# Eight gated layers on eight cores: merged early transfers, 128-row mixing weights, key folds on array quarters, causal keys in the shared layer

## The chip, the cores and the metric

One Trainium2 chip, all 8 cores. Each core runs the same program on half a batch entry: 128 rows of one of 4 entries of 256 rows. Nothing is exchanged between cores. The time is the device time of the slowest core, in microseconds (us). Engines: TensorE (PE, its weight loads PEld), VectorE (DVE), ScalarE (ACT), GpSimd (POOL), SyncE (SP), which issues all transfers. All data is float32 except two small bfloat16 tables for the causal mask.

## The reference, cut to what matters

```python
# x (4, 256, 256), ctx (4, 256, 64); ln = layernorm; every g is a gate
x = x + tanh(g_xattn[0]) * graph(ctx, ln(x))      # sim = ctx Wq (ctx Wk)^T; keep the 76 largest of 256 in a row,
                                                  # sigmoid, average with its transpose, mix with ln(x) by gamma
x = x + tanh(g_ffn[0]) * moe(ln(x))               # 16 experts, 6 taken, SwiGLU width 176, and a shared one of 352
x = x + tanh(g_xattn[1]) * latent(ln(x), ctx)     # 16 heads; q = ln(x) Wq w_kc_q W_qr; k = rope(ctx) W_kr; v = rope(ctx)
x = x + tanh(g_ffn[1]) * ternary(ln(x))           # three matrices quantised to -1, 0, 1 by their mean |w|, width 704
x = x + tanh(g_xattn[2]) * shared(ln(x), ctx)     # 16 heads in 4 groups; keys and values are ctx itself
x = x + tanh(g_ffn[2]) * lora(ln(x))              # dense base and 8 low-rank experts, 2 taken
x = x + tanh(g_xattn[3]) * causal(ln(x), ctx)     # 16 heads of 16; k, v = ctx Wkv_expand; causal mask
x = x + tanh(g_ffn[3]) * adapter(ln(x))           # 8 relu adapters of rank 16, 2 taken
```

## The kernel before

A core keeps its 128 rows of x in one tile X (128 x 256). The eight layers follow each other, each with a norm: VectorE makes mean and variance, GpSimd the reciprocal root (`rstd`), VectorE the normalised rows XN, TensorE turns them (`turn`), ScalarE copies them to XT. Each engine's program is written out by hand; order between engines is by semaphores. The 8 PSUM banks are handed round by a list of fills (`all_fills`): TensorE waits in `begin` until the bank's last content was drained, a reader waits in `wait_filled`.

The front (0 to 32 us) does three things at once.
- The selection of the graph layer, on VectorE: per row 9 rounds of `max` and `match_replace` over two 128x256 score tiles, then a compare-and-multiply (AM). The gate products and the first normalise stand inside this loop, after rounds 1 and 2. The graph transposes (L1117) then give X its second part.
- The folding of the latent layer's weights, on TensorE with ScalarE copying every result out: `fold_keys` (L1006, W_kr times the rotated context kvT, heads in pairs on 64 columns each), `fold_mixed` (L1027, w_kc_q times W_qr, 192 deep, as two chunks of 96 rows), `fold_mix` (L1037, transposes), `fold_query` (L1047, times Wq), `fold_gather` (L1057, transposes), each four times. kvT is the rotated context, made by GpSimd (VV), transposed by TensorE (L1091) and copied by ScalarE (L408).
- The transfers, all issued by SyncE in one order: the start tile, x, gates, three rope tables, the identity, key weights (`wkr1`), then mixing weights and query weights by turns (`mix1` 0.59 MB each in 96 rows, `wq1` 0.52 MB), router, six of seven expert groups (1.57 MB, in 128 rows). Behind a wait for the last mixed fold: the two big matrices of the ternary layer (`w12`, `w3`), the last expert group, causal key and value weights, output weights.

The expert stage (32 to 68 us) is `up(g)` (L1141, gate and up products into two banks) and `down(g - 1)` (L1154) by turns for 7 groups. ScalarE makes tanh of the gate part, and after group 5 the sums of |w12| (L489); TensorE waits for these (`weight_means`, L1163) ahead of the last group. Then come the causal layer's key products (L1185, `k3`) and value products (L1190, `v3`), `weight_means` again, the first output fold (L1016) and the turn of the latent layer.

An attention layer (latent, shared, causal) is four items of four heads. `scores(n)` fills two banks, VectorE reduces maxima, ScalarE makes exponentials (L526), TensorE turns them (L1206), VectorE or ScalarE copies, then values, inverses and output. `keep_busy(count, bank)` (L1065) puts count products of ones times ones on TensorE, two instructions each; nothing reads them. In the shared layer the rows are padded (XNP) and turned at L1400; ScalarE then casts identity and mask to bfloat16. `turned` puts 4 fillers ahead of the first turn of the shared and the causal layer.

## Time and profile before

| | |
|---|---|
| median of 3 runs | 171.66 us (171.32 to 175.35) |
| profiled execution | 170.7 us |
| its spans, 8 cores | 165.0 to 168.9 us, slowest core 7 |
| TensorE busy, core 7 | 155.8 us, 92% of the span, 1278 products |
| weight loads | 125.2 us, 74% |
| VectorE busy | 96.1 us, 57% |
| ScalarE busy | 64.5 us, 38% |
| GpSimd busy | 13.9 us, 8% |
| moved by DMA | 23.24 MB |
| chain that ended last | TensorE 48%, DMA 24%, sync queue 9%, VectorE 9% |

The span runs from the first to the last instruction of a core; the device time has some 2 us more around it. Busy shares are means over stages with different limits. The chain that ended last is followed back from the last instruction, at each step to what released it.

### The profile page before, as it was taken

What the parts mean: (1) busy time and instruction counts of PE and PEld (TensorE: products, weight loads), DVE (VectorE), ACT (ScalarE), POOL (GpSimd) and SP (SyncE); (2) the same over time, 40 slices, a digit from 0 to 9 for tenths busy, and PEclk for the clock granted to TensorE, in tenths of its full rate; (3) what the DMA queues carried; (4) which work ended last, traced back from release to release, by engine and by line L of the source; (5) the groups of instructions that cost most, each with busy time, mean ns of one, the idle gap of its engine ahead of it and who ended that gap; (6) DMA issues with size and microseconds to landing.
All of it is one profiled execution on the core that took longest, in us unless ns stands there. A gap on an engine that the chain in (4) does not pass through costs nothing.

```text
span 168.9 us, 3324 instructions; the slowest of 8 cores (165.0 to 168.9 us)
## 1 busy us (share of the span) xinstructions
PE 155.8 (92%) x1278; PEld 125.2 (74%) x1278; DVE 96.1 (57%) x268; ACT 64.5 (38%) x181; POOL 13.9 (8%) x41
## 2 busy tenths in 40 slices
PE   7999898799999989999999998978999999899983
PEld 6886455789999979777676687965987777778671
DVE  0599953454523357438599744234787541788441
ACT  3253545321111084436883103114961022596020
POOL 2410004200000000120000010010000111210010
PEclk9999999999999999999999999997599999999997
DMA  3899999999999999994000000000000000000000
GB/s 70 154 233 273 273 322 367 315 341 343 341 324 335 342 255 390 265 340 159 4 0 0 6 0 0 0 0 4 0 0 4 0 0 0 6 0 4 0 2 31
DMA packets 6911, 23.24 MB, mean 138 GB/s; under 512 B 1048, under 2 KB 3312, under 8 KB 6128
## 3 DMA queue, kind: packets, MB, share of 16 engines
q1 hardware_dynamic: 6896, 23.03, 44.2%
q8 instruction: 10, 0.16, 0.4%
q14 instruction: 5, 0.04, 0.1%
HBM read 22.90 MB, written 0.13 MB: 136 GB/s over the span
## 4 chain that ended last, share of the span: by engine, by line
PE 48%; DMA 24%; SPq 9%; DVE 9%; issue 3%; ACT 2%; POOL 2%; DVEq 0%; ACTq 0%; POOLq 0%
DMA WE<-in_experts 16%; DMA arena<-in_wq 9%; PE PS L1206 5%; PE PS L1065 4%; PE PS L1227 4%; PE PS L1348 3%; SPq L315 3%; PE PS L1242 3%; SPq L317 3%; PE PS L1272 3%; PE PS L1286 2%; PE PS L1016 2%; PE PS L1275 2%; PE PS L1260 2%; PE PS L1222 2%
## 5 line engine op out<-in xcount | busy, mean ns | idle before, releaser
L1141 PE MATMUL PS<-XT,WE 128*128 128x128 f32 x200 | 23.8, 276 | 0.5 <-DMA WE<-in_experts 0.4
L1065 PE MATMUL PS<-ones 128*128 128x128 f32 x136 | 23.0, 307 | 1.1 <-DVE absum L658 1.1
L1141 PEld LDWEIGHTS PS<-XT,WE 128*128 128x128 f32 x200 | 23.2, 192 | 1.0 <-DMA WE<-in_experts 0.8
L1065 PEld LDWEIGHTS PS<-ones 128*128 128x128 f32 x136 | 19.8, 213 | 4.3 <-issue 3.0
L526 ACT ACTIVATE WE<-PS,NM,RS 128x256 f32<-128x256 f32 x32 | 17.6, 574 | 5.0 <-DVE NM L790 2.7
L1206 PE MATMUL PS<-ident,WE 128*128 128x128 f32 x96 | 14.0, 288 | 1.0 <-ACT WE L526 0.6
L796 DVE TENSOR_REDUCE NM<-PS 128x2 f32<-128x512 f32 x16 | 9.9, 682 | 7.5 <-PE PS L1227 7.5
L806 DVE COPY WE<-PS 128x512 f32<-128x512 f32 x20 | 12.9, 673 | 1.9 <-PE PS L1206 1.9
L1206 PEld LDWEIGHTS PS<-ident,WE 128*128 128x128 f32 x96 | 11.5, 148 | 2.6 <-ACT WE L526 1.0
L408 ACT ACTIVATE WE<-PS 128x512 f32<-128x512 f32 (+3 forms) x13 | 6.3, 495 | 17.7 <-PE PS L1206 7.9
L495 ACT ACTIVATE early<-PS 128x512 f32<-128x512 f32 (+2 forms) x7 | 3.9, 552 | 22.0 <-PE PS L1141 22.0
L760 DVE SCALAR_TENSOR_TENSOR gated<-early,PS 128x512 f32<-128x512 f32 (+2 forms) x7 | 4.4, 628 | 13.7 <-ACT early L495 9.7
L1154 PE MATMUL PS<-WE,early 128*128 128x256 f32 x50 | 11.9, 381 | 0.0
L352 POOL TENSOR_TENSOR RS<-MV,eps 128x1 f32<-128x1 f32 x8 | 1.7, 208 | 119.3 <-DVE MV L623 119.3
L1154 PEld LDWEIGHTS PS<-WE,early 128*128 128x128 f32 x50 | 9.0, 190 | 1.1
L526 ACT ACTIVATE WE<-PS,NM 128x256 f32<-128x256 f32 x16 | 7.3, 492 | 2.9 <-DVE NM L796 2.9
L1227 PE MATMUL PS<-arena,WE 32*128 32x256 f32 x64 | 7.5, 458 | 0.8 <-ACT WE L408 0.7
L788 DVE TENSOR_REDUCE NM<-PS 128x4 f32<-128x1024 f32 (+1 forms) x5 | 5.0, 1007 | 5.0 <-PE PS L1222 5.0
L1227 PEld LDWEIGHTS PS<-arena,WE 32*128 32x128 f32 x64 | 5.3, 211 | 2.3 <-issue 1.0
L408 ACT ACTIVATE XT<-PS 128x256 f32<-128x256 f32 x6 | 2.3, 383 | 12.1 <-PE PS L987 10.3
L526 ACT ACTIVATION_READ_ACCUMULATOR WE<-PS,NM,RS 128x1 f32 x32 | 6.8, 214 | 0.0
L693 DVE MAX8 g<-early 128x8 f32<-128x256 f32 x18 | 6.7, 416 | 0.1
(209 smaller groups left out, 263.7 us busy)
## 6 DMA issues: line engine op xcount, KB each, us to landing
WE<-in_experts SPq DMA_DIRECT2D x5, 1536.0 KB, 31.9
arena<-in_out SPq DMA_DIRECT2D x4, 640.0 KB, 19.0
arena<-in_mix SPq DMA_DIRECT2D x4, 576.0 KB, 10.8
arena<-in_wq SPq DMA_DIRECT2D x4, 512.0 KB, 15.5
arena<-in_w SPq DMA_DIRECT2D x1, 1408.0 KB, 31.2
WE<-in_experts SPq DMA_DIRECT2D x1, 1152.0 KB, 19.0
WE<-in_experts SPq DMA_DIRECT2D x1, 768.0 KB, 26.7
arena<-in_w3T SPq DMA_DIRECT2D x1, 640.0 KB, 31.2
```

The source lines that it names most:

```text
L315: sp.dma_start(w3[:, 0:full, :], a["w3T"][0:P * full, :].rearrange("(p c) d -> p c d", c=full)) \
L317: sp.dma_start(w3[0:H1 - full * P, full, :], a["w3T"][full * P:H1, :]).then_inc(mlp3_loaded, 16)
L408: last = act.activation(dst, src(PS[:, bank, :]), ACT.Copy)
L526: last = act.activation(PR[:, n, k * S:(k + 1) * S], PS[:, bank, i * S:(i + 1) * S], ACT.Exp, bias=NM[:, n, k:k + 1], scale=1.0 if phase = ...
L693: in_turn(dve.max(g8[:, i, :], work[:, i, :]))
L796: dve.tensor_reduce(NM[:, n, 2 * x:2 * x + 2], PS[:, bank, :].rearrange("p (i s) -> p i s", i=2), AX, ALU.max, negate=True).then_inc(raw_m ...
L806: dve.tensor_copy(by_pair(n, x), pair_in_bank(PS[:, bank, :])).then_inc(drained[bank], 1)
L1065: mm(PS[:, bank, 0:P], ones[:, :], ones[:, :], start=True, stop=True)
L1141: last = mm(PS[:, bank, f * P:(f + 1) * P], w[:, c, f * P:(f + 1) * P], XT[:, c, :], start=c == 0, stop=c == 1)
L1154: last = mm(PS[:, bank, 0:D], H[:, g % 2, f * P:(f + 1) * P], E_d[g][:, f, :], start=c0 + f == 0, stop=c0 + f == CH0 - 1)
L1206: last = pe.transpose(PS[:, bank, (2 * t + i) * P:(2 * t + i + 1) * P], PR[:, n, at:at + P], ident[:, :])
L1227: last = mm(at, (q3 if causal else XTP)[rows, j, :], keys, start=not causal, stop=not causal or i == 1, tile_position=(PAD * a, 0))
```

## The change

- Early transfers merged: x and gates are one transfer (`first`), rope tables, identity and router weights another (`tables`), issued second. The rotated context is made ahead of the first rstd on GpSimd; kvT is made twice, on rows 0 to 63 and 64 to 127, by products with the identity.
- Mixing weights in 128 rows: depth 192 is cut into 128 and 64; the 64-deep parts of two heads lie in the two row halves. `fold_mixed` puts its result in two banks.
- `fold_keys` makes two groups a call, on four quarters of the array; called twice, not four times. The order of folds, banks and ScalarE's copies changes; the graph transposes stand behind the last query fold.
- Selection: the gate factors are made by ScalarE and GpSimd, normalise and the first add stand behind the compare-and-multiply.
- GpSimd clears XNP and wq_pad only after the second normalised rows (`xn_ready` 2).
- The last expert group is issued with the others, ahead of `w12`.
- `k3` and `v3` leave the end of the expert stage: `k3` 0 stands ahead of the shared turn, `k3` 1 and `v3` behind the second scores of the shared layer. `fold_out(0)` stands ahead of the means.
- The bfloat16 casts go to the latent layer. Fillers: 10 to 2, 4 to 3, two more between mixed folds, 6 and 2 around the expert turn in place of 1, 1; 2 behind the shared turn; 2 in place of 4 ahead of the first turned item of the shared layer.

```diff
@@ fills
-    folds = ["keys0", "mixed0", "keys1", "mix0", "mixed1", "query0", ...]
+    folds = [(0, "keys0"), (1, "keys1"), (3, "mixed0"), (7, "mixed1"), (0, "mix0"),
+             (1, "query0"), (0, "mix1"), (3, "mixed2"), (1, "gather0"), (0, "query1"), (1, "mix2"),
+             (6, "keys2"), (7, "keys3"), (0, "gather1"), (3, "mixed3"), (1, "query2"), (6, "mix3"),
+             (1, "gather2"), (7, "query3")]
@@ sync
-            sp.dma_start(X[:, :], a["x"]).then_inc(first_loaded, 16)
-            sp.dma_start(gates[:, :], a["gates"]).then_inc(first_loaded, 16)
-            for dst, name in ((ctxN, "ctxN"), (ctxNs, "ctxNs"), (ropeN, "ropeN")):
-                sp.dma_start(dst, a[name]).then_inc(rope_loaded, 16)
-            sp.dma_start(ident[:, :], a["ident"]).then_inc(ident_loaded, 16)
+            sp.dma_start(tables[:, :], a["tables"]).then_inc(tables_loaded, 16)
+            sp.dma_start(first[:, :], a["first"]).then_inc(first_loaded, 16)
-            for g in range(NG - 1):
+            for g in range(NG):
                 experts(g)
...
-            experts(NG - 1)
@@ gpsimd
             wait_filled(pool, "fold", "query", 3)
+            pool.wait_ge(xn_ready, 2)
             pool.memset(XNP, 0.0)
@@ vector, in the loop of rounds
-                if r == 1:
-                    gate_products()
-                if r == 2:
-                    normalise(counted=True)
-                    dve.wait_ge(xn_ready, 1)
-                    link(dve.scalar_tensor_tensor(X[:, :], XN[:, :], CA[:, 0:1], X[:, :], ALU.mult, ALU.add))
@@ vector, behind AM
+            normalise(counted=True)
+            dve.wait_ge(products_ready, 1)
+            dve.wait_ge(xn_ready, 1)
+            link(dve.scalar_tensor_tensor(X[:, :], XN[:, :], CA[:, 0:1], X[:, :], ALU.mult, ALU.add))
@@ tensor
-            def fold_keys(n):
+            def fold_keys(m):
+                banks = [begin("fold", "keys", 2 * m + half) for half in range(2)]
                 for h in range(4):
-                    rows, at = DC * (h % 2), (h // 2) * S
-                    last = mm(PS[rows:rows + DC, bank, at:at + S], wkr1[:, 4 * n + h, :], kvT[:, :],
-                              start=True, stop=True)
+                    for half in range(2):
+                        k, rows, at = slice(DC * half, DC * half + DC), DC * (h % 2), (h // 2) * S
+                        last = mm(PS[rows:rows + DC, banks[half], at:at + S], wkr1[k, 4 * m + h, :], kvT[k, :],
+                                  start=True, stop=True)
...
@@ fold_mixed
-                for c in range(2):
-                    for h in range(4):
-                        rows, at = DC * (h % 2), (h // 2) * P
-                        last = mm(PS[rows:rows + DC, bank, at:at + P], wqr1[n][:, c, h * DC:(h + 1) * DC],
-                                  wkq1T[n][:, c, h * P:(h + 1) * P], start=c == 0 and h < 2, stop=c == 1,
-                                  skip_group_check=True)
+                out = [PS[DC * (h % 2):DC * (h % 2) + DC, bank - 1 + h // 2, 0:P] for h in range(4)]
+                for h in range(4):
+                    mm(out[h], wqr1[n][:, h, :], wkq1T[n][:, h, :], start=True, stop=False, skip_group_check=True)
+                for h in (0, 2, 1, 3):
+                    k = slice(DC * (h // 2), DC * (h // 2) + DC)
+                    last = mm(out[h], wqr1[n][k, 4 + h % 2, :], wkq1T[n][k, 4 + h % 2, :], start=False, stop=True,
+                              skip_group_check=True)
@@ the order of TensorE's front
-            keep_busy(10, 6)
+            keep_busy(2, 6)
...
+            fold_mix(3)
+            fold_gather(2)
+            fold_query(3)
             for i in range(2):
                 wait_drained(pe, "sim", i)
             bank = begin("graph", 0)
...
-            fold_mix(3)
-            fold_gather(2)
-            keep_busy(1, 5)
-            fold_query(3)
+            fold_gather(3)
+            keep_busy(6, 5)
             turn("moe")
-            fold_gather(3)
-            keep_busy(1, 5)
+            keep_busy(2, 5)
@@ attention of the shared layer
                 scores(phase, 1)
+                if phase == "shared":
+                    causal_keys(1)
+                    causal_values()
@@ ahead of the shared turn, and behind it
             centred("wb", wb_2)
+            causal_keys(0)
...
+            keep_busy(2, 4)
             wait_drained(pe, "shared", "turn", 0)
```

## Rows read from the trace of the kernel before

**Rows 1.** Spans of cores and their mean granted clock.
```profile
core 4: 165.9 us, clock 0.997
...
core 7: 168.9 us, clock 0.974
```

**Rows 2.** Page, 40 slices of the span: TensorE clock and DMA share in tenths.
```profile
PEclk9999999999999999999999999997599999999997
DMA  3899999999999999994000000000000000000000
```

**Rows 3.** Windows, core 7: busy per engine (instructions), clock, DMA share, GB/s.
```profile
16.00:20.00 4.00, 3.74 (x36) 2.34 (x38) 4.00 (x19) 2.40 (x5) 0.00 (x0) 1.00 1.02 273
...
45.00:50.00 5.00, 5.00 (x41) 4.82 (x40) 1.97 (x3) 0.60 (x1) 0.00 (x0) 1.00 1.01 338
```

**Rows 4.** Timeline, core 7, the fold: start us, us, engine, line, instruction, wait.
```profile
4.28 0.48 SPq L291 DMA_DIRECT2D arena<-in_wkr  x1
...
9.85 0.36 ACT L408 ACTIVATE kvT<-PS 64x256 f32<-64x256 f32 x1
...
10.55 1.08 PE L1006 MATMUL PS<-kvT,arena 64*64 64x256 f32 x8
...
12.42 1.09 PE L1027 MATMUL PS<-arena 96*64 96x128 f32 x16
...
21.53 1.08 PE L1047 MATMUL PS<-arena,PM 128*64 128x256 f32 x8 [1.19 <-DMA arena<-in_wq]
...
26.40 0.44 PE L1117 MATMUL PS<-ident,early 128*128 128x128 f32 x2
```

**Rows 5.** Timeline, core 7, from graph to experts.
```profile
29.14 1.56 DVE L631 TENSOR_SCALAR XN<-X,MV,RS 128x256 f32<-128x256 f32 x1 [1.03 <-POOL RS L353]
29.59 0.96 POOL L381 MEMSET arena<- 128x1024 f32 x1
...
30.75 0.44 PE L964 MATMUL PS<-ident,XN 128*128 128x128 f32 x2 [1.69 <-DVE XN L631]
...
32.15 2.92 PE L1141 MATMUL PS<-XT,WE 128*128 128x128 f32 x24
```

**Rows 6.** Timeline, core 7, the expert stage.
```profile
35.48 3.65 PEld L1141 LDWEIGHTS PS<-XT,WE 128*128 128x128 f32 x32 [0.28 <-DMA WE<-in_experts]
...
59.44 1.48 ACT L489 ACTIVATE less<-arena 128x1536 f32<-128x1536 f32 x1
...
62.67 0.38 PE L1163 MATMUL PS<-absum,ones 128*128 128x2 f32 x2 [0.24 <-ACT less L489]
...
63.49 2.05 PE L1141 MATMUL PS<-XT,WE 128*128 128x128 f32 x16 [0.44 <-DMA WE<-in_experts]
```

**Rows 7.** Timeline, core 7, from experts to the latent layer.
```profile
68.07 1.99 PE L1185 MATMUL PS<-start,wk 64*128 64x256 f32 x8
...
69.45 0.38 DVE L645 TENSOR_SCALAR XN<-X,MV 128x256 f32<-128x256 f32 x1
...
71.16 1.08 PE L1016 MATMUL PS<-arena 128*64 128x256 f32 x8
...
72.18 0.44 PE L964 MATMUL PS<-ident,XN 128*128 128x128 f32 x2
```

**Rows 8.** Timeline, core 5, start of the shared layer.
```profile
112.79 0.66 PE L1400 MATMUL PS<-ident,arena 128*128 128x128 f32 x4 [0.98 <-DVE arena L641]
...
114.14 2.00 PE L1227 MATMUL PS<-arena,WE 32*128 32x256 f32 x24 [0.69 <-ACT WE L408]
...
116.06 1.16 PE L1065 MATMUL PS<-ones 128*128 128x128 f32 x8
```

**Rows 9.** Windows around the clock's fall: core 7, then core 5.
```profile
112.40:115.80 3.40, 1.74 (x17) 1.10 (x19) 1.07 (x3) 1.89 (x5) 0.73 (x2) 0.99 0.00 0
115.80:122.60 6.80, 6.80 (x40) 5.58 (x32) 4.47 (x9) 5.20 (x24) 0.00 (x0) 0.50 0.01 2
...
112.40:115.80 3.40, 2.32 (x28) 1.94 (x28) 1.42 (x4) 1.46 (x5) 0.00 (x0) 1.00 0.02 5
```

More of the change, by code:

```diff
@@ L50 @@
 PAD = 32
+FIRST_TURN = {"shared": 2, "causal": 4}
 LAYER = {"latent": 0, "shared": 1, "causal": 2}
@@ L70, in all_fills @@
     order = [(4, ("qk", 0)), (5, ("sim", 0)), (4, ("sim", 1)), (3, ("kr", 0))]
-    folds = ["keys0", "mixed0", "keys1", "mix0", "mixed1", "query0", "mix1", "keys2", "gather0", "mixed2", "query1",
-             "mix2", "keys3", "gather1", "mixed3", "query2", "mix3", "gather2", "query3"]
-    order += [((0, 1, 2, 7, 3)[k % 5], ("fold", name[:-1], int(name[-1]))) for k, name in enumerate(folds)]
-    order += [(6, ("graph", 0)), (3, ("moe", "turn", 0)), (6, ("fold", "gather", 3)), (7, ("moe", "router", 0))]
+    folds = [(0, "keys0"), (1, "keys1"), (3, "mixed0"), (7, "mixed1"), (0, "mix0"),
+             (1, "query0"), (0, "mix1"), (3, "mixed2"), (1, "gather0"), (0, "query1"), (1, "mix2"),
+             (6, "keys2"), (7, "keys3"), (0, "gather1"), (3, "mixed3"), (1, "query2"), (6, "mix3"),
+             (1, "gather2"), (7, "query3")]
+    order += [(bank, ("fold", name[:-1], int(name[-1]))) for bank, name in folds]
+    order += [(4, ("graph", 0)), (0, ("fold", "gather", 3)), (3, ("moe", "turn", 0)), (7, ("moe", "router", 0))]
     for g in range(NG):
@@ L82, in all_fills @@
             order += [(7, ("abs", 0))]
-    order += [(2, ("k3", 0)), (3, ("v3", 0)), (0, ("k3", 1)), (5, ("abs", 1)), (1, ("fold", "out", 0)),
-              (7, ("latent", "turn", 0)), (6, ("latent", "q", 0)), (7, ("latent", "q", 1))]
+    order += [(1, ("fold", "out", 0)), (5, ("abs", 1)), (7, ("latent", "turn", 0)), (6, ("latent", "q", 0)),
+              (7, ("latent", "q", 1))]
     order += attention_fills("latent")
@@ L87, in all_fills @@
     order += [(k, ("ternary", "up", k)) for k in range(3)] + [(3, ("ternary", "y", 0))]
-    order += [(0, ("centred", "wb", 0)), (7, ("shared", "turn", 0))] + attention_fills("shared")
+    order += [(0, ("centred", "wb", 0)), (6, ("k3", 0)), (7, ("shared", "turn", 0)), (5, ("k3", 1)), (4, ("v3", 0))]
+    order += attention_fills("shared")
     order += [(7, ("lora", "turn", 0)), (6, ("lora", "down", 0)), (3, ("centred", "dr", 0)),
@@ L999, in centred @@
                 end(last, "centred", what, 0)
[L1001 to L1003 removed]
+            def fold_keys(m):
+                banks = [begin("fold", "keys", 2 * m + half) for half in range(2)]
                 for h in range(4):
[L1005 to L1008 removed]
+                    for half in range(2):
+                        k, rows, at = slice(DC * half, DC * half + DC), DC * (h % 2), (h // 2) * S
+                        last = mm(PS[rows:rows + DC, banks[half], at:at + S], wkr1[k, 4 * m + h, :], kvT[k, :],
+                                  start=True, stop=True)
+                        if h == 3:
+                            end(last, "fold", "keys", 2 * m + half)
             def fold_out(n):
@@ L1187, in _, with causal_values @@
                 end(last, "k3", k)
-            bank = begin("v3", 0)
-            for t in range(2):
-                last = mm(PS[:, bank, t * D:(t + 1) * D], ctxT[:, t * P:(t + 1) * P], wv_3[:, :], start=True, stop=True)
-            end(last, "v3", 0)
-            weight_means(1, 2, 3)
-            fold_out(0)
+            def causal_values():
+                bank = begin("v3", 0)
+                for t in range(2):
+                    last = mm(PS[:, bank, t * D:(t + 1) * D], ctxT[:, t * P:(t + 1) * P], wv_3[:, :],
+                              start=True, stop=True)
+                end(last, "v3", 0)
             def turned(phase, n):
```

157 lines of the change are left out of this document (84 added, 73 removed).

## The prediction

> **What bounds the kernel now.** I read the table of cores first. Core 7 ends last, 3.0 us after core 4, at a lower mean clock [rows 1]. The slice row of the clock then says where: two slices at 7 and 5 tenths, some 114 to 122 us in, on the slowest core [rows 2]; the windows of that stretch put it at 1.2 GHz from 115.8 to 122.6 us [rows 9], while core 4 has a mean of 0.997 over its whole span [rows 1]. So the time is set by a core that pays about 3 us for a fall of the clock, on top of a program that costs 166 us.
>
> The second reading is of the DMA row: full from slice 2 to slice 17, then empty [rows 2]. The weights stream for the first half, but at two rates: 273 GB/s while the mixing weights go, 338 GB/s under the expert weights, both at a DMA share of 1.0 [rows 3]. TensorE is nearly never idle after 32 us, so in what follows a microsecond of its program is a microsecond of the span unless a row shows a wait beside it. Before 32 us it waits for weights and for VectorE's chain [rows 4, 5].
>
> **The front: fold and selection.** I follow TensorE from the first key fold at 10.55 us to the graph transposes at 26.40 us [rows 4]: 15.85 us.
> Where it starts: the fold needs kvT, which ScalarE copies at 9.85 us because it stands in ScalarE's order behind the tanh and the copy of the selection, not because of its own input [rows 4]. Merged transfers bring the rotated context earlier, but ScalarE's order is unchanged, so I keep 10.5 us and give the merging no gain at this place. Selection: five small gate products and the first normalise with its add leave the loop, so the edges are ready earlier; but VectorE then waits for the graph transposes on TensorE, which stand later in the program, and waited for them before. Cost and gain: nothing, TensorE's order covers it. Three small copies added to ScalarE end before the scores are filled.
> - Key folds: four calls of 1.08 us become two. In each, eight products lie on four quarters of the array (64 rows by 64 columns). The row before has four products on two column halves [rows 4]. If four quarters run at once, a call still takes 1.08: -2.16. If only two at once, it takes twice that: 0. I take the first; the trace of before has row strips and column strips overlapping, not both, and the shared scores do 12 products in 2.00 us on four row strips, 0.17 each where one product of 256 columns alone takes about 0.43 [rows 8].
> - Mixed weights: 16 instructions, eight products, 1.09 us [rows 4]. Now four with 128 rows on two halves and four with 64 rows on quarters: half of 1.09, and half of that half, 0.82. Four calls: -1.1. Without overlap of quarters: 0.
> - Fillers: two more between folds, +0.5 (four take 1.16 [rows 8]).
> - Ahead of the graph now stand one more mix (two transposes, 0.44 as in the turn [rows 5]), one gather and one query fold (1.08 [rows 4]): +2.0.
> - Wait for query weights: 1.19 us at 21.53 us [rows 4]. It goes if those land 3.4 us earlier. The issue of the key weights moves from 4.28 us [rows 4], with seven transfers ahead of it, to some 2.5 us, with three: 1.8 us. The rest is the rate. From the first mixing weights to these there are some 2.8 MB; at 273 GB/s they take 10.3 us, at 338 GB/s 8.3: 2.0 us. Together 3.8, enough: -1.2. If 128 rows bring no rate, 1.8 us, and a stall of 1.6 stays.
> - New waits for ScalarE's copies, since the first two key copies now stand ahead of the first mixed one: I put +0.8, between 0 and 2.
> Sum: 15.85 - 2.16 - 1.1 + 0.5 + 2.0 - 1.2 + 0.8 = 14.7. The graph starts at 25.2 us: **-1.15**.
>
> The Trainium skill's page "DMA: Bandwidth & Descriptors", under "Why a DMA increments its semaphore by 16 and not by 1", has a 96-partition tile spread over all 16 engines, just as 128 partitions are. By that the mixing weights gain nothing, and the time would be that of rival D below. By that rule the trace agrees in one point, a DMA share of 1.0 in both stretches, and not in the other, a rate 19% lower in the first [rows 3]. I follow the rate.
>
> **From graph to experts.** 26.40 to 32.15 us, 5.75 us. Inside it one normalisation of 256 columns takes 1.56 us, while GpSimd clears a 128x1024 tile beside it [rows 5]; the next like it, with nothing beside it, takes 0.38 us [rows 7]. The new wait holds the clearing until this normalisation is over: **-1.2**, bounds -0.9 and -1.2. What is queued behind the wait on GpSimd are the clearing, the next layer's rstd and the scaled keys, none wanted before the expert stage is over. The last gather and six fillers fill the wait for VectorE instead of a query fold; they end before the normalised rows come. Experts begin at 29.8 us instead of 32.15.
>
> **Expert stage.** Two waits for expert weights, 0.28 and 0.44 us [rows 6], go, as the last group no longer stands behind the big matrices of the next layer: **-0.7**. Gate and up of a group take TensorE 3.65 us of weight loads [rows 6] and the down products come on top; DMA brings a group, 1.57 MB, in 4.6 us at 338 GB/s, so the stage stays with TensorE. In exchange those matrices land after the last group. ScalarE sums them from 59.44 us on, twice 1.48 us, and TensorE stands still until both sums are there at 62.67 [rows 6]. They are wanted by 56.9 us now. Before, they had landed by 59.44 at the latest; the last group ahead of them adds 2.3 us (0.79 MB at 338 GB/s), the front takes 3.8 off: 57.9 at the latest. I give it nothing, bound +1.
>
> **Causal keys moved.** Between the last expert and the latent turn lie key products (1.99 us for eight instructions [rows 7]), value products (half as many of the same kind, 1.0), the means and an output fold (1.08). Normalised rows wait from 69.83 us on; the turn starts at 72.18 [rows 7]. After it, only the fold and the means remain, 1.4 us, which end before the rows: the turn starts at the rows' time, **-2.3**. The output weights that it needs gain the 3.8 us of the front too.
> In the shared layer the first half (1.0) falls into the wait of 0.98 us for the padded rows [rows 8]: nothing; if that wait were gone, 1.0. Two fillers go into the 0.69 us wait for the copy: nothing. The second half and the values, 2.0 us, stand ahead of the third scores, less two fillers (0.58) and a little waiting for ScalarE: **+1.3**, bounds +0.8 and +2.0. ScalarE's part, 1.3 us of copies ahead of the second set of exponentials, moves those by the same 1.3, so it hides beside TensorE's delay and not in addition to it. The bfloat16 tables, three short copies of ScalarE, go to the latent layer ahead of its last exponentials; TensorE's outputs and turns of the items before lie beside them: 0, bound +0.3.
>
> **Sum:** -1.15 - 1.2 - 0.7 - 2.3 + 1.3 = **-4.05**.
>
> **The clock.** Ahead of the fall core 7's TensorE was busy 1.74 of 3.40 us, core 5's 2.32, and core 5 did not fall [rows 9]. Idle there are just the 0.98 and 0.69 us of rows 8. Both are filled now (1.0 and 0.5 of work). I expect no fall there. Then the slowest core is one like core 4, 165.9 us, in place of 168.9: **-3.0**. On core 7 alone it would be about 2.8.
>
> **Against the median.** The profiled execution took 170.7 us, its slowest core 168.9, so 1.8 lie around the span. The median of three is 171.66, 1.0 above. 168.9 - 4.05 - 3.0 = 161.9; + 1.8 + 1.0 = **164.7**.
>
> **Rivals.**
> A. As forecast: 164.7; with the bounds of the terms 163.5 to 166.3. Chance 0.48.
> B. The clock falls all the same, there or in a new place. For it: the front has a new idle stretch, since nine fillers fewer stand ahead of the key fold, some 2 us by the filler of rows 8. The shared fall costs 3.0 again, 167.7; one short fall of half that, 166.2. Against: the fills in the shared layer are larger than the waits. Chance 0.27, price 3.0.
> C. Quarters don't overlap: the change then doesn't do what its words say. +2.16 and +1.1, so the graph starts 2.1 us later than before: 168.0. For it: no row has strips of rows and of columns at once. Against: each kind overlaps by itself. Chance 0.10. By the Trainium skill's page "TensorEngine Tiling (Array Packing)", under "Key Properties", changing the tiling mode drains TensorE, and the new mixed fold changes it inside a call; that would go this way.
> D. The mixing weights come no faster in 128 rows, as rows are dealt out alike: +1.6, 166.3. For it: the DMA share is full in both stretches. Against: the two rates [rows 3]. Chance 0.10.
> E. Slower than before: the matrices of the next layer come late. Place: TensorE's wait ahead of the last expert group. Each microsecond that they land after 56.9 us is one of the span, as ScalarE's two sums follow the landing. To lose all 7 us they must land after 63.9; at 65 us it is 172.8. For it: they stand last now, and their issue still waits for the last mixed fold. Against: all bytes ahead of them are 2.3 us more than before. Chance 0.05.
>
> **Range and chances.** A alone 163.5 to 166.3. With B, D and most of C: 163.2 to 168.3. Two per cent is about what a measurement of this kernel tells from no change: faster means below 168.2. All of A and D, three quarters of B and half of C: 0.83, less 0.05 for what I don't see, 0.78; same 0.17; slower 0.05.
>
> **What the profile after would show.** Key folds of 16 instructions in about 1.1 us (2.1 is C); mixed folds about 0.8; a rate near 340 GB/s from 12 to 20 us (270 is D); graph transposes near 25.2, experts near 29.8; a normalisation of 0.4 us ahead of the expert turn; no wait of the expert matmuls for DMA; latent turn some 1.7 us after the last expert product; a mean clock of 0.99 or more on all cores, with a full row of nines at 114 to 122 us; value products ahead of the third scores. Most likely to be wrong: the waits for ScalarE in the fold, and where the clock falls.

## The result, and the profile after

| | before | after |
|---|---|---|
| median | 172.19 us (20 runs, 169.47 to 176.36) | 173.13 us (20 runs, 171.75 to 174.62) |
| profiled execution | 170.7 us | 173.33 us |
| spans of the cores | 165.0 to 168.9 us | 167.4 to 171.1 us |
| lies around the span | 1.8 us | 2.2 us |

The ratio is 1.013, with a 95% interval of 1.0092 to 1.0168: the changed kernel is 1.3% slower. The ratio compares the fast runs of each kernel, while the medians are over all of its runs, slow ones too, and stand only 0.5% apart. The forecast was 164.7 us with a range of 163.2 to 168.3. A difference of 1.3% is less than the 2% that the prediction asked of a change, but the interval lies wholly above 1: even the sign of the forecast was wrong.

The cores, the slices of the clock and the windows of the two rates come first, as in [rows 1 to 3]. Cores of after, with span and mean granted clock:

```profile
core 0: 171.1 us, clock 0.962
...
core 3: 168.5 us, clock 0.980
...
core 7: 167.4 us, clock 0.982
```

The slices of core 0, the slowest:

```profile
PEclk9987999999999999999999999999569999999996
DMA  4899999999999998791000000000000000000000
```

Windows of core 7 (busy time of TensorE, its weight loads, VectorE, ScalarE, GpSimd; clock, DMA share, GB/s):

```profile
16.00:20.00 4.00, 4.00 (x40) 2.27 (x36) 4.00 (x18) 2.04 (x5) 0.00 (x0) 1.00 0.97 329
45.00:50.00 5.00, 5.00 (x40) 4.79 (x39) 2.07 (x3) 0.60 (x1) 0.00 (x0) 1.00 0.96 333
```

The reader sees two low places in the clock where [rows 2] has one, and not one core whose clock is 0.99 or more: before, core 4 had 0.997. The rate under the mixing weights is what it should be, 329 GB/s against the 273 of [rows 3].

I then set the times at which the stages start beside each other, core by core. The front of core 7, for [rows 4], TensorE alone (start, us, line, instruction, wait):

```profile
10.33 1.09 PE L1019 MATMUL PS<-kvT,arena 64*64 64x256 f32 x16 [1.63 <-ACT kvT L411]
...
12.21 0.66 PE L1040 MATMUL PS<-arena 128*64 128x128 f32 x8
12.80 0.45 PE L1043 MATMUL PS<-arena 64*64 64x128 f32 x8
13.18 0.71 PE L1080 MATMUL PS<-ones 128*128 128x128 f32 x4
...
15.75 1.08 PE L1062 MATMUL PS<-arena,PM 128*64 128x256 f32 x8 [0.52 <-issue]
...
24.52 0.63 PE L1072 MATMUL PS<-tables,less 128*128 128x128 f32 x4 [0.42 <-ACT less L411]
...
26.09 0.44 PE L1134 MATMUL PS<-tables,early 128*128 128x128 f32 x2
```

A key fold of sixteen instructions takes 1.09 us: the quarters of the array overlap. No row waits for a transfer. From the first key fold to the graph transposes it is 15.76 us all the same, against 15.85.

From graph to experts, and the end of the expert stage, for [rows 5 to 7], core 7:

```profile
28.83 0.42 DVE L656 TENSOR_SCALAR XN<-first,MV,RS 128x256 f32<-128x256 f32 x1 [1.03 <-POOL RS L354]
29.30 0.44 PE L976 MATMUL PS<-tables,XN 128*128 128x128 f32 x2 [0.45 <-DVE XN L656]
29.37 0.53 POOL L383 MEMSET arena<- 128x512 f32 x1 [0.57 <-DVE XN L656]
```

```profile
61.13 0.38 PE L1177 MATMUL PS<-absum,ones 128*128 128x2 f32 x2 [0.45 <-ACT less L502]
65.35 1.13 PE L1168 MATMUL PS<-WE,early 128*128 128x256 f32 x4 [0.21 <-DVE early L785]
68.23 0.44 PE L976 MATMUL PS<-tables,XN 128*128 128x128 f32 x2 [0.43 <-DVE XN L670]
```

The normalisation takes 0.42 us, the clearing runs behind it. The latent turn waits for its rows and for nothing else, as foretold.

The shared layer of core 0, for [rows 8], is where the time went:

```profile
114.75 1.13 PE L1203 MATMUL PS<-start,wk 64*128 64x256 f32 x4
...
115.53 0.47 ACT L543 ACTIVATE WE<-PS,NM 128x256 f32<-128x256 f32 x1 [1.52 <-DVE NM L808]
115.72 1.02 PE L1211 MATMUL PS<-wv,start 64*128 64x256 f32 x4
...
117.34 0.61 ACT L522 ACTIVATE arena<-PS 128x512 f32<-128x512 f32 x1
117.81 0.68 ACT L411 ACTIVATE V<-PS 128x256 f32<-128x256 f32 x2
...
118.55 1.13 PE L1246 MATMUL PS<-arena,WE 32*128 32x256 f32 x8 [1.80 <-ACT V L411]
```

The new products went to banks 5 and 4, and these two banks are where the third scores go. ScalarE empties them only behind four exponentials (115.53 to 117.3 us). So TensorE stands still for 1.80 us ahead of the third scores, and then its clock falls. Windows of core 0, for [rows 9], before and after that fall:

```profile
115.00:120.60 5.60, 3.80 (x25) 2.85 (x25) 3.17 (x6) 4.96 (x20) 0.00 (x0) 1.00 0.01 3
120.60:127.40 6.80, 6.80 (x46) 5.25 (x48) 4.50 (x9) 3.71 (x16) 0.00 (x0) 0.50 0.00 0
```

Seven of the eight cores fall there, four of them for 6.8 us and three for 3.4. Three cores (0, 2, 6) also fall at 11.4 to 12.2 us, where the key fold has been waited for: 2.68 us on core 0, 1.63 on core 7, which did not fall.

The stages, from cores that did not fall in the stage named:

| stage, us | before | after |
|---|---|---|
| first key fold to graph | 13.9 to 16.6, core 7 15.85 | 15.77, with a fall 17.3 |
| graph to expert turn | 4.35 | 3.21 |
| expert turn to latent turn | 41.0 to 42.4, core 7 41.43 | 38.7, core 7 38.93 |
| latent turn to ternary turn | 29.79 | 29.98 |
| shared turn to the next turn | 17.26, with a fall of 6.8 us 20.1 | 20.51, with a fall of 3.4 us 22.1, of 6.8 us 23.6 to 23.7 |
| last turn to the end of the last addition to x | 6.37 | 6.68 |

### The profile page after: what moved, and what is told of

Same layout as the page of the kernel before. It is cut to its first block, busy times and chain, and to the rows that moved or that the text cites. A ratio compares the mean times of both kernels' runs of the same rounds, so it can differ in the third digit from the quotient of the medians.

```text
span 171.1 us, 3329 instructions; the slowest of 8 cores (167.4 to 171.1 us)
## 1 busy us (share of the span) xinstructions
PE 155.9 (91%) x1282; PEld 123.4 (72%) x1282; DVE 94.8 (55%) x263; ACT 64.5 (38%) x184; POOL 14.3 (8%) x43
## 4 chain that ended last, share of the span: by engine, by line
PE 67%; DVE 15%; ACT 6%; issue 5%; DMA 3%; POOL 2%; SPq 1%; DVEq 0%; ACTq 0%; POOLq 0%
PE PS L1155 11%; PE PS L1080 5%; PE PS L1225 5%; PE PS L1168 5%; PE PS L1246 4%; PE PS L1370 3%; DMA first<-in_first 3%; PE PS L1261 3%; PE PS L1062 2%; PE PS L1305 2%; PE PS L1294 2%; PE PS L1279 2%; ACT less L502 2%; DVE arena L750 2%; PE PS L1241 2%
## 5 line engine op out<-in xcount | busy, mean ns | idle before, releaser
L1155 PE MATMUL PS<-XT,WE 128*128 128x128 f32 x200 | 23.7, 276 | 0.0
L1080 PEld LDWEIGHTS PS<-ones 128*128 128x128 f32 x134 | 19.3, 209 | 5.0 <-issue 3.7
L1225 PE MATMUL PS<-tables,WE 128*128 128x128 f32 x96 | 14.4, 295 | 1.0 <-ACT WE L543 0.6
L1225 PEld LDWEIGHTS PS<-tables,WE 128*128 128x128 f32 x96 | 11.9, 152 | 2.6 <-ACT WE L543 1.0
L1168 PE MATMUL PS<-WE,early 128*128 128x256 f32 x50 | 12.2, 383 | 0.2 <-DVE early L785 0.2
L646 DVE BATCH_NORM_STATS2 BN<-first 128x6 f32<-128x256 f32 x8 | 3.4, 428 | 6.1 <-DMA first<-in_first 5.8
```

The lines of the kernel that those rows point to most:

```text
L1080: mm(PS[:, bank, 0:P], ones[:, :], ones[:, :], start=True, stop=True)
L1155: last = mm(PS[:, bank, f * P:(f + 1) * P], w[:, c, f * P:(f + 1) * P], XT[:, c, :], start=c == 0, stop=c == 1)
L1168: last = mm(PS[:, bank, 0:D], H[:, g % 2, f * P:(f + 1) * P], E_d[g][:, f, :], start=c0 + f == 0, stop=c0 + f == CH0 - 1)
L1225: last = pe.transpose(PS[:, bank, (2 * t + i) * P:(2 * t + i + 1) * P], PR[:, n, at:at + P], ident[:, :])
```

## The experiments

In each section the ratio is to the kernel before in the same session, with its 95% interval.

**1. Other banks for the moved products**

```diff
-(5, ("k3", 1)), (4, ("v3", 0))]
+(6, ("k3", 1)), (7, ("v3", 0))]
```

> The changed kernel with one edit: the second key products and the value products of the causal layer go to banks 6 and 7 in place of 5 and 4. In the changed kernel banks 4 and 5 are those of the third scores of the shared layer, and TensorE stands 1.80 us ahead of these scores until ScalarE has copied. Theory A (the bank is the cause): the third scores no longer wait, the stretch from the shared turn to the turn of the low-rank layer falls from 20.5 us (on a core whose clock does not fall) to 18.6 to 19.2, fewer cores show a fall of the clock at 117 to 128 us, time 1.5 to 3 us under the changed kernel. Rival B (the added work itself, on TensorE or ScalarE, is what costs): the wait moves to the next item's banks and the stretch stays at 20 us or above, time within 0.5 us of the changed kernel.

168.51 us, ratio 0.9799 [0.9741, 0.9857]. Shared turn to the next turn is 18.90 us on all eight cores, and none falls there. The third scores of core 0:

```profile
114.18 1.02 PE L1211 MATMUL PS<-wv,start 64*128 64x256 f32 x4
115.14 1.13 PE L1246 MATMUL PS<-arena,WE 32*128 32x256 f32 x8
115.80 0.61 ACT L522 ACTIVATE arena<-PS 128x512 f32<-128x512 f32 x1
116.28 0.68 ACT L411 ACTIVATE V<-PS 128x256 f32<-128x256 f32 x2
116.46 0.71 PE L1080 MATMUL PS<-ones 128*128 128x128 f32 x4 [0.19 <-ACT arena L522]
```

ScalarE copies as late as before, but the third scores no longer wait for it. What is left is a wait of 0.19 us by the fillers that stand next in bank 6. Two bank numbers turn 1.3% slower into 2.0% faster. Four cores still fell at 11.5 to 11.8 us.

**2. The wait kept, but filled**

```diff
                     causal_values()
+                    keep_busy(6, 7)
```

> The changed kernel with its banks as they are, and six fillers behind the value products of the shared layer, so that TensorE's wait of 1.8 us for ScalarE stays but is filled. Theory A (the wait is the cause, in two steps: 1.6 us of the program, and a clock fall that the idle time brings): no core falls in the shared layer, shared turn to lora turn 20.5 us on all cores in place of 20.5 to 23.6, time near 170.5 us. Rival (the fall comes from something else than idle time, say the load of the layer): falls stay on most cores, time 173. Rival (the fillers delay the third scores by themselves): shared turn to lora turn above 21 us.

170.2 us, ratio 0.9903 [0.9872, 0.9935]. The stage is 20.51 us on all eight cores and no clock falls in it:

```profile
114.34 1.60 PE L1080 MATMUL PS<-ones 128*128 128x128 f32 x12
...
115.48 0.68 ACT L411 ACTIVATE V<-PS 128x256 f32<-128x256 f32 x2
...
116.21 1.13 PE L1246 MATMUL PS<-arena,WE 32*128 32x256 f32 x8 [0.27 <-ACT V L411]
```

This splits the loss. The wait itself costs 170.2 - 168.5 = 1.7 us by the medians, the falls that its idle time brings 173.1 - 170.2 = 2.9 us. By the ratios, each taken within its own session, it is 1.0% and 2.3% of 172, so 1.8 and 3.9 us; the intervals of these ratios reach 0.3 to 0.6% either way.

**3. ScalarE's copies first, the banks as they are**

```diff
-                exponents(phase, 0)
                 if phase == "shared":
                     causal_keys_out(1)
                     causal_values_out()
+                exponents(phase, 0)
```

> The changed kernel with its banks 5 and 4, but ScalarE copies the second keys and the values ahead of the first four exponentials of the shared layer instead of behind them. Theory A (the bank makes TensorE wait for copies that stand behind 1.8 us of exponentials): TensorE's third scores wait 0.5 us or less instead of 1.80, but the exponentials start 1.3 us later and the first turned item waits some 0.4 us for them; shared turn to lora turn 19.3 to 19.9 us, between the 18.9 of other banks and the 20.5 of the change; time 169.5 to 171. Rival (ScalarE's order is not what is waited for): 20.5 us and the falls as in the change, 173.

173.02 us (4 runs), ratio 1.0122 [1.0038, 1.0206]. The stage was sized rightly, 19.5 us on the two cores that did not fall; the time was not, as six cores fell. TensorE of core 0:

```profile
115.92 1.49 PE L1246 MATMUL PS<-arena,WE 32*128 32x256 f32 x8 [0.81 <-ACT V L411]
```

So 0.81 us here, with the pauses around it, is enough for falls on six cores, of 3.4 us on four and 10.2 us on two. The order of the copies is what is waited for, but shortening the wait by half saves nothing.

**4. Key and value products back at the end of the expert stage**

```diff
@@ behind the last expert products
+            causal_keys(0)
+            causal_keys(1)
+            causal_values()
@@ ahead of the shared turn
-            causal_keys(0)
@@ behind the second scores of the shared layer
-                    causal_keys(1)
-                    causal_values()
```

> The changed kernel with the causal key and value products back at the end of the expert stage. Theory A (the move is what cost): from expert turn to latent turn 41.0 us again in place of 38.7 (+2.3), from the shared turn to the turn of the low-rank layer 17.3 in place of 20.5 or more, falls of the clock there on fewer cores than the 7 of 8; net 1 to 3 us under the changed kernel, and about 1 us under the kernel before, from the front. Rival B (the move is neutral and the front costs): time within 0.5 us of the changed kernel, the gain of the shared layer eaten by the latent turn.

169.29 us, ratio 0.9846 [0.9789, 0.9903]. Expert turn to latent turn 41.02 us, the shared stage 17.27, no fall in it. The move gains 2.3 us in one place and costs 1.64 in the other once the banks are right. That difference, some 0.6 us, is the whole gain of moving, and the measured times (169.29 and 168.51) agree with it.

**5. The front filled, the banks as they are**

```diff
-            keep_busy(3, 6)
+            keep_busy(11, 6)
             pe.wait_ge(keys_loaded, 16)
```

> The changed kernel with eight more fillers behind the transposes of the rotated context, where TensorE is idle 1.6 to 2.7 us ahead of the first key fold. Theory: the idle stretch lets the clock fall on 3 of 8 cores at 11 to 12 us, which costs 1.6 us there; filled, no core falls before 15 us, the graph transposes stand 15.8 us behind the first key fold on all cores, experts begin at 32.1 us at the latest in place of 33.0, and the time is up to 1.5 us less. Rival: the fall has another cause (or comes whatever is filled) and 2 or more cores still show it, or the fillers run past the kvT copy and push the fold back by what the fall cost; time the same.

174.46 us, ratio 1.0183 [1.0126, 1.0241]: slower than the change itself, not faster as expected. No core fell before 15 us and the fold took 15.77 us on all, but eleven fillers are long: on three cores the fold started at 12.2, 12.4 and 14.2 us. On one of them TensorE's first instructions ran at about half pace, and the fillers took 4.43 us in place of 2.72. The clock rows show no fall there; that this is a low clock at the start is my reading.

```profile
9.83 4.43 PE L1080 MATMUL PS<-ones 128*128 128x128 f32 x22
14.19 0.66 PE L1019 MATMUL PS<-kvT,arena 64*64 64x256 f32 x8
```

All eight cores fell in the shared layer, and these set the time.

**6. Banks 6 and 7, and seven fillers in front**

```diff
-            keep_busy(3, 6)
+            keep_busy(7, 6)
             pe.wait_ge(keys_loaded, 16)
```

> The changed kernel with the second key products in bank 6 and the value products in bank 7, and seven fillers instead of three between the transposes of the rotated context and the first key fold. Theory A (the early falls come from TensorE's idle time ahead of the key fold, 2.44 us on a core that fell): four fillers at the low clock fill 1.2 us more, no core falls before 15 us, keys to graph is 15.8 us on all cores instead of 17.3 on four of them, and the time is 1.4 us under that of the banks alone, 167.1 us. Rival (the fillers only push the key fold back, as eleven of them did on four cores by 0.6 to 3 us): keys to graph 15.8 but the fold starts later by as much, time 168.5. Rival (less idle is still idle): cores still fall, 168.5.

168.41 us, ratio 0.9814 [0.9749, 0.988]. No core falls before the end of its work, the front is 15.77 us on all; and the time is that of experiment 1 (168.51). The expected 1.4 us did not come: cores that had fallen gain 1.6 us, yet the mean span of all cores is the same, 164.99 us in both. In this trace the fold starts at 10.5 to 11.6 us, little later than in experiment 1 (10.7 to 11.2). But in three of the six runs a core with a clock of 0.99 or more has a span of 166.7 us or above, where no such core was above 165.9 in experiment 1. What delays such a core is seen with the same seven fillers in the trace of experiment 11, core 0, where ScalarE's copy ended at 10.41 us:

```profile
9.77 3.36 PE L1081 MATMUL PS<-ones 128*128 128x128 f32 x14
13.05 1.22 PE L1020 MATMUL PS<-kvT,arena 64*64 64x256 f32 x16
```

The fillers take 3.36 us there in place of 1.83, end after the copy, and push the fold back.

**7. The kernel before with the shared layer's waits filled**

```diff
             centred("wb", wb_2)
+            keep_busy(4, 4)
...
             end(last, "shared", "turn", 0)
+            keep_busy(2, 4)
             wait_drained(pe, "shared", "turn", 0)
```

> The kernel before with four fillers ahead of the shared turn and two behind it, over TensorE's two waits of 0.98 and 0.69 us there, and nothing else. Theory A (the falls at 115.8 us come from this idle time, as the prediction held): no core falls between 110 and 125 us, shared turn to lora turn 17.3 us on all cores instead of 20.1 on three, the time 2 to 3 us below the kernel before, 169.5 to 170.5. Rival (the fall has another cause): three cores still fall, time unchanged. Rival (a core that has other falls sets the time): the shared falls are gone but the time drops by under 1.5 us, as the cores that fell at 31.6 us end 1.6 us earlier than those that fell later.

171.62 us, ratio 0.9963 [0.9906, 1.002]. No core falls between 110 and 125 us, and that stage is 17.26 us on all eight. The cause of [rows 9] is as the prediction read it. The price is not: the time hardly moves. Over the runs compared, the slowest core's mean span goes from 169.25 us to 168.65. What is left are falls at 18 to 36 us (cores 1, 3 and 5 of this trace) and fronts of different length.

**8. The kernel before with the clearing held back**

```diff
             wait_filled(pool, "fold", "query", 3)
+            pool.wait_ge(xn_ready, 2)
```

> The kernel before with one line: GpSimd waits for the second normalised rows ahead of clearing the padded tiles. Theory: the normalisation takes 0.4 us in place of 1.56, from graph transposes to expert turn 3.2 us in place of 4.35, TensorE is idle less ahead of the expert turn (two cores fell there before), but the second expert group lands as before at 35.4 us and takes back about 0.8 of the 1.15; time 0.3 to 1.5 us less. Rival: all of it is taken back by the wait for expert weights, time the same.

172.69 us, ratio 1.0036 [0.998, 1.0092]: no difference. Graph to expert turn is 3.21 us, 1.14 less, and expert turn to latent turn is 41.0 to 42.9 in place of 41.0 to 42.4, on average 42.1 in place of 41.5: with the old transfers the waits for expert weights take back about half of what was saved. They are 0.28 us (a wait for weight loads) and 0.44 in [rows 6], and here, on core 7:

```profile
35.10 3.84 PE L1142 MATMUL PS<-XT,WE 128*128 128x128 f32 x32 [0.74 <-DMA WE<-in_experts]
...
63.65 2.05 PE L1142 MATMUL PS<-XT,WE 128*128 128x128 f32 x16 [0.98 <-DMA WE<-in_experts]
```

The other half does not show in the time either; three cores of this trace fall in the shared layer and one in the fold.

**9. Both repairs of the kernel before**

> The kernel before with both repairs that did nothing by themselves: GpSimd's clearing held back until the second normalised rows, and the six fillers around the shared turn. Theory A (the slowest of eight cores is set by whichever fall or late start is left, so one repair shows nothing): no falls at 115 us, graph to expert turn 3.2 us, some cores may still fall at 31 to 33 us or not, since the idle time there is 1.1 us shorter; time 170.0 to 171.0, below either repair alone. Rival (the slowest core is set by when the transfers start, not by falls): 171.5 to 172.5, as before, with no fall on the slowest core.

171.25 us, ratio 0.9945 [0.9888, 1.0002]. In the trace no clock falls on any core before the end of the work. The spans still go from 164.5 to 167.2 us: the fold takes 13.9 to 17.0 us and the expert stage 41.3 to 42.5. On cores 0, 4 and 7 TensorE waits 0.3 to 0.7 and 0.5 to 1.0 us for expert weights. So even without falls the cores of the kernel before end 2.7 us apart, by when their fold starts and by waits for transfers in these two stages. Whether both repairs together gain anything stays open: the interval just holds 1, and in eight of the eleven other runs of this kernel the slowest core has a clock of 0.964 to 0.977, so falls came back.

**10. Mixing weights in 96 rows again, with banks 6 and 7**

```diff
-        mix1 = [cut(P, 6 * (P + DC)) for _ in range(4)]
+        mix1 = [cut(96, 2 * 4 * (P + DC)) for _ in range(4)]
```

> The changed kernel with banks 6 and 7, and with the mixing weights back in two chunks of 96 rows: their transfers, their fold of sixteen instructions and ScalarE's copy from one bank are those of before. Theory A (128 rows bring the rate): GB/s at 16 to 20 us falls from some 315 to some 275, TensorE waits for mixing or query weights in the fold, keys to graph grows from 15.8 to 17.3 or more, the time is 1.5 us above the 168.5 of the banks alone. Rival D (rows make no difference, the rate came with the merged transfers): rate above 300, keys to graph 15.8, time 168.5.

170.81 us, ratio 0.9899 [0.985, 0.9947]: by the ratios 1.0% or 1.7 us above experiment 1. Windows of core 0, whose rate is the lowest of the eight with 96 rows (236 to 272) and with 128 (315 to 342), first with 96 rows, then experiment 1 with 128:

```profile
16.00:20.00 4.00, 3.08 (x30) 1.96 (x30) 4.00 (x18) 1.53 (x4) 0.00 (x0) 1.00 1.03 236
```

```profile
16.00:20.00 4.00, 3.48 (x37) 2.19 (x38) 4.00 (x18) 2.11 (x6) 0.00 (x0) 1.00 0.98 315
```

and TensorE's waits with 96 rows:

```profile
18.01 1.09 PE L1040 MATMUL PS<-arena 96*64 96x128 f32 x16 [0.60 <-DMA arena<-in_mix]
...
20.98 1.98 PE L1060 MATMUL PS<-arena,PM 128*64 128x256 f32 x8 [1.29 <-DMA arena<-in_wq]
```

The rows bring the rate, and with it some 1.7 us. The way is not quite the expected one. Keys to graph is 15.9 to 17.1 us on the six cores without a fall, not 17.3 or more; on core 0 a fall of 6.8 us comes behind the waits shown, and it is 20.84.

**11. The last expert group behind the big matrices again** (one execution, with experiment 6's banks and fillers)

> The changed kernel with banks 6 and 7 and seven fillers ahead of the key fold, and the last expert group issued behind the two big matrices again. Theory A (the prediction's 0.7 us for this was too much: of the two waits one was for weight loads that run beside products): a wait of 0.2 to 0.5 us for expert weights ahead of the last group, ScalarE's sums and the wait for them 0.2 us earlier, expert turn to latent turn 38.9 to 39.3 us in place of 38.7. Rival (0.7 as predicted): 39.4 us or more. Rival (with 128-row weights the stream is ahead anyway): 38.7, no wait.

169.14 us; expert turn to latent turn 38.7 us on all cores, no wait for expert weights. This part of the change does nothing once the mixing weights come in 128 rows.

**12. Keys and values in place of fillers**

```diff
@@ ahead of the low-rank layer's turn
-                in_wait(phase, 0)
+                causal_keys(1)
@@ behind the causal layer's query products
-            keep_busy(3, FILLS["causal", "turn", 0][0])
+            causal_values()
             wait_drained(pe, "v3", 0)
             attention("causal")
```

> The changed kernel with seven fillers ahead of the key fold, and with the second key products and the value products out of the shared layer: the keys stand in place of three fillers ahead of the turn of the low-rank layer (1.13 us for 0.83), the values in place of three fillers behind the query products of the causal layer (1.02 for 0.83), four fillers again ahead of the shared layer's first turned item. Theory A (work costs nothing only where it takes the place of fillers, not where it is put before a wait that another engine ends): shared turn to lora turn 17.3 to 17.6 us in place of 18.9, lora to causal turn 5.7, causal to adapter turn 20.7 to 20.9, sum of the three 1.2 us less; time 167.2 us. Rival (ScalarE's copies of 0.6 and 0.68 us delay its next copy or the exponentials by as much): the three stages gain 0.3 us at most, 168.1.

167.61 us, ratio 0.982 [0.9754, 0.9885]. Shared stage 17.61 us as expected, but causal to adapter turn is 21.87 in place of 20.65. I had left the wait for the copied values ahead of the causal scores, and made the change's mistake again:

```profile
136.51 1.13 PE L1214 MATMUL PS<-wv,start 64*128 64x256 f32 x4
...
137.74 0.66 ACT L411 ACTIVATE V<-PS 128x256 f32<-128x256 f32 x2 [0.52 <-PE PS L1214]
138.51 1.62 PEld L1249 LDWEIGHTS PS<-arena,WE 32*128 32x128 f32 x24 [1.27 <-issue]
138.54 2.00 PE L1249 MATMUL PS<-arena,WE 32*128 32x256 f32 x24 [0.90 <-ACT V L411]
```

**13. The same, the wait moved to the first reader**

```diff
-            wait_drained(pe, "v3", 0)
             attention("causal")
...
                 turned(phase, 1)
+                if phase == "causal":
+                    wait_drained(pe, "v3", 0)
                 inverse_rows(phase, 0)
```

> The kernel with the second keys in the low-rank layer and the values behind the causal query products, now with TensorE's wait for the copied values moved from ahead of the causal layer's first scores to ahead of its first value products, which are the first to read them. Theory A (the 1.22 us that the values cost there is this wait, 0.90 us, and what follows from it, not the work): TensorE's wait ahead of the first causal scores is 0.3 us or less, causal to adapter turn 20.7 to 21.0 us in place of 21.9, time 1.0 us under the kernel with the early wait, 166.6 us. Rival (ScalarE's 0.66 us copy delays the exponentials and so the first turned item): 21.3 to 21.6 us, time 167.2.

167.85 us, ratio 0.9711 [0.9618, 0.9804]. Causal to adapter turn is 20.93 to 20.95 us on all cores, 0.94 less than in 12, and the scores follow the values with nothing between:

```profile
136.70 1.13 PE L1214 MATMUL PS<-wv,start 64*128 64x256 f32 x4
137.76 2.00 PE L1249 MATMUL PS<-arena,WE 32*128 32x256 f32 x24
```

The mean span of all cores drops from 164.71 to 163.85 us. The medians do not show it; two cores started the fold at 13 us here, behind fillers that took 3.0 and 3.4 us.

**14. The rotated context copied first** (three fillers in front again)

```diff
             gate_factors()
+            evacuate(("kr", 0), (kvT[:, :], lambda ps: ps[:, 0:S]))
             for i in range(2):
                 wait_filled(act, "sim", i)
```

> The same kernel as with the late wait, with three fillers instead of seven ahead of the key fold, and with ScalarE copying the rotated context ahead of the selection's tanh instead of behind it. Theory A (the front's start is set by ScalarE's order, as the prediction read it, and the idle time ahead of the fold is this same wait): the first key fold starts at 8.5 to 9.5 us instead of some 11, no idle time of over 1 us ahead of it and no early fall; but keys to graph grows from 15.8 to 16.5 to 17.3 us, as the mixing and query weights now come just in time. Net the graph starts 0.5 to 1.5 us earlier, time 165.6 us. Rival (the transfers bound the front in any case): TensorE waits for weights by as much as it starts earlier, 166.6 us, and those waits can bring a fall, 168. Rival (the selection's edges come later by the copy): no gain.

166.93 us, ratio 0.9689 [0.9612, 0.9766]: the fastest, 3.1% below the kernel before, though nearer to the rival's 166.6 than to the 165.6 expected. On four cores the fold starts at 8.4 to 9.2 us. ScalarE and TensorE of core 4:

```profile
8.02 0.38 ACT L411 ACTIVATE kvT<-PS 128x256 f32<-128x256 f32 x1 [1.24 <-PE PS L1109]
8.62 0.66 ACT L459 ACTIVATE early<-PS 128x256 f32<-128x256 f32 x2 [0.21 <-DVE early L700]
```

```profile
8.77 1.09 PE L1022 MATMUL PS<-kvT,arena 64*64 64x256 f32 x16
```

The copy fits into ScalarE's idle time, and the fold then takes 16.0 to 16.8 us, as the weights come just in time. The graph starts 1 to 2 us earlier there. On the other four (1, 2, 5 and 6) the fold starts at 10.5 to 11.2. There TensorE's turns of the context end late (8.64 to 9.67 us on core 2), as the products ahead of them take longer: four filler instructions 1.22 us, 0.71 on the four cores that start early. Two things were changed at once: the early starts come from the copy's place, but that no core starts at 13 us any more can come from the four fillers left out.

## Why the prediction was wrong, step by step

The forecast put a full-clock core at 161.9 us and made it the slowest. Over the 15 runs compared the slowest core of the changed kernel had 170.94 us on average. Some 4.6 us of this gap are terms of the sum; most of the rest are falls.

- **Keys in the shared layer, +1.3 with bounds 0.8 and 2.0: failed.** It was 3.25. The bound allowed for "a little waiting for ScalarE". The step looked at the engines' order and not at the list of fills, where it stands in plain sight that k3 1 and v3 take the third scores' banks. The work without the wait is 1.64 (experiments 1, 4), within the bounds. The step let ScalarE's copies hide beside TensorE's delay. That has it the wrong way round: TensorE waited for the copies. The Trainium skill's page "Perfetto Trace Analysis", under "Matmuls", says that independent groups should rotate through different banks, so that the evacuation of one overlaps the next group's products. By that the trace agrees: the third scores waited 1.80 us with the banks shared and not at all with others.
- **The clock: no fall in the shared layer, -3.0: failed twice.** The two idle stretches were filled, a third, longer one was made. That is rival B's outcome, a fall there all the same, by a wait that the prediction did not see; it is worth 2.9 to 3.9 us (experiment 2). And the price was wrong in itself: removing those falls from the kernel before moved its time by -0.4% with an interval that holds zero (experiment 7). I compared the slowest core with core 4, at full clock, not with the core that would be slowest next. In none of the 33 runs of before that were compared in four sessions was the slowest core one with a clock of 0.99 or more, and where the shared falls are taken away, those that fell or waited in front are next.
- **Graph start, -1.15: failed.** On the unfallen cores of after it is 26.6 us on average, against 26.2 for the eight of before. The key folds gave their 2.1 and the waits their 1.2. The mixed folds gave nothing of the 1.1: from the start of one to the next instruction it is 0.97 us now (12.21 to 13.18), and 0.92 at best before (24.51 to 25.43). I had compared durations, which overlap. The larger error is the reading of one core: the fold of before starts at 9.8 to 12.6 us and ends at 25.5 to 26.7. On the three cores that start last it takes 13.88 us and waits for no transfer; those that start early wait for weights, core 7 among them, so a late start cost little. After the change nothing waits for a transfer, and every late start is paid.
- **The front's new idle stretch: named, not priced into the forecast.** It brought a 3.4 us fall on three cores, 1.6 us each. "ScalarE's order is unchanged, so I keep 10.5" was read rightly (11.1 on core 0), and it was the thing to repair (experiment 14).
- **Graph to experts, -1.2: right**, 1.14, by the mechanism named. Alone it is worth nothing (experiment 8).
- **Expert waits -0.7 and latent turn -2.3: 2.5 of 3.0** on core 7. The turn came at the rows' time. Of the two waits, the 0.28 us was one of weight loads beside running products, and 0.21 us came back as a wait for VectorE. The order of the last group had no part in it (experiment 11).
- **128 rows bring the rate: right.** 329 GB/s against 273, and by experiment 10 worth some 1.7 us. Rival D falls, and with it the inference from the Trainium skill's page "DMA: Bandwidth & Descriptors", under "Why a DMA increments its semaphore by 16 and not by 1", that 96 rows, spread over the same 16 engines, move as fast; by that rule the trace agrees only in the share, full in both.
- **Quarters overlap: right for the key folds.** Rival C falls for them; the mixed folds, as said above, gained nothing. Rival E, late matrices: nothing of it.
- **Casts in the latent layer, 0 with bound 0.3:** 0.2. The end grew by 0.3 us, not foreseen.

Shown by experiments are the bank wait, its falls, the price of 128 rows, the size of the move, and the value of ScalarE's order. Only read from traces, and not tried, are the 2.1 us of the key folds, the 1.2 us of the query-weight wait, and that the casts are the 0.2 us in the latent layer.

## What to carry to other kernels

When work is moved behind other work, look up which buffer it writes, who has that buffer next, and what the draining engine has to do before it; then put each wait at the first reader. A fall of the clock costs what the slowest core gains without it, so read all cores, and ask which is slowest next. A stage that transfers bound forgives a late start; once it is faster, it doesn't.

## What the runs showed of the hardware

- At 16 to 20 us, where the DMA share is full and mixing and query weights are on their way, a core gets 236 to 290 GB/s with mixing weights in 96 rows (eight cores of two traces), 310 to 345 in 128 rows (eight cores of three).
- Sixteen instructions of 256 columns on four quarters of the array take 1.09 us; before, eight on two column halves took 1.08.
- The same idle stretch brings a fall on some cores and not on others: 1.80 us in the shared layer, seven of eight; 0.81 us with pauses around it, six of eight; 2.44 us ahead of the fold, a core that fell. Filled with products that nobody reads, none of eight. The falls seen lasted 3.4, 6.8 or 10.2 us, at 1.2 GHz in place of 2.4. One of 3.4 us cost 1.6 us, one of 6.8 us 2.8 to 3.2, where TensorE bounds.
- The same 14 filler instructions ahead of the key fold took 1.83 us on some cores and 2.4 to 3.4 on others, with no fall in the clock rows.
- VectorE's normalisation of 256 columns took 1.56 us beside GpSimd's clearing of a tile and 0.42 without.
- What lies around the span grew from 1.8 us (the kernel before, and all kernels built from it) to some 2.15 (all kernels built from the changed one). And VectorE's read of its accumulator starts 0.40 us after the start of its instruction in the last layer, in place of 0.09, which is the 0.3 us by which the end grew. Neither was followed up.
